# Layer 0 of a four-layer recurrent model: the capacity-routed experts run over lists of chosen tokens instead of over all tokens

### What does this kernel compute?

```python
s = L0_attn(xn)          # linear attention, layer norm, one gelu MLP (128-512-128), layer norm
g = silu(L0_ffn(xn))
x = x + s * g

def L0_ffn(x, router_w, router_b, w1, b1, w2, b2):     # E = 8 experts, 128-512-128
    scores = softmax(xf @ router_w + router_b, axis=-1)
    G, idx = top_k(scores.T, K)                        # K = 256 tokens for each expert
    toks = xf[idx]
    h1 = relu(einsum('ekh,ehf->ekf', toks, w1) + b1[:, None, :])
    eo = einsum('ekf,efh->ekh', h1, w2) + b2[:, None, :]
    contrib = (eo * G[..., None]).reshape(-1, h)
    return zeros_like(xf).at[idx.reshape(-1)].add(contrib)
```

### Which lines change?

Layer 0's experts no longer run over all tokens. While the linear attention runs, the normalised tokens are stored to DRAM (`xn_rows`) and a DRAM buffer of sums (`gated_sum`) is cleared. `choice` also loads all 8 experts' weights and biases. A new phase, `lists`, ranks each expert's 256 tokens, turns the ranks into lists of token numbers and gates by one-hot matmuls, lays the lists out by partition over a DRAM round trip, and issues 16 gathers of 128 rows. Behind norm0b, a new phase, `experts0`, runs each expert over its 256 gathered tokens and adds gate times output into `gated_sum` with 16 indirect DMAs that accumulate, in pairs, one expert after the other. `bias0` is gone, since the bias is added before the gate. `mix0` is written out without a loop and loads `gated_sum` block by block.

```diff
@@ -784,31 +784,31 @@
     with Scope(nc, phase) as s:
         sg = s.sb("sg", [P, 2, 512])
+        g_loaded = [s.sem(f"g_loaded{n}") for n in range(NB)]
         sg_ready, sg_free, mixed = map(s.sem, ("sg_ready", "sg_free", "mixed"))
         block = s.enter_context(nc.Block())
-        flat = lambda t, n: t[:, :, :].rearrange("p t d -> p (t d)")[:, bass.ts(n, 512)]
+        flat = lambda t, n: t[:, :, :].rearrange("p t d -> p (t d)")[:, n * 512:(n + 1) * 512]
+        @block.sync
+        def _(sp):
+            for n in range(NB):
+                sp.dma_start(m.G[:, n * TPB:(n + 1) * TPB, :], m.gated_sum[n * 512:(n + 1) * 512, :].rearrange("(t p) d -> p t d", p=P)).then_inc(g_loaded[n], 16)
         @block.scalar
         def _(act):
-            with act.Fori(0, NB // 2) as i:
-                for k in range(2):
-                    n = i * 2 + k
-
-                    act.wait_ge(sg_free, n + 1)
-                    act.activation(sg[:, k, :], flat(m.G, n), ACT.Silu).then_inc(sg_ready, 1)
+            for n in range(NB):
+                act.wait_ge(g_loaded[n], 16)
+                if n >= 2:
+                    act.wait_ge(sg_free, n - 1)
+                act.activation(sg[:, n % 2, :], flat(m.G, n), ACT.Silu).then_inc(sg_ready, 1)
         @block.vector
         def _(dve):
-            dve.sem_inc(sg_free, 2)
-            with dve.Fori(0, NB // 2) as i:
-                for k in range(2):
-                    n = i * 2 + k
-                    dve.wait_ge(sg_ready, n + 1)
-                    dve.tensor_tensor(sg[:, k, :], sg[:, k, :], flat(m.S, n), ALU.mult).then_inc(mixed, 1)
-                for k in range(2):
-                    n = i * 2 + k
-                    dve.wait_ge(mixed, n + 1)
-                    dve.tensor_tensor(flat(m.X, n), flat(m.X, n), sg[:, k, :], ALU.add).then_inc(sg_free, 1)
+            for n in range(NB):
+                dve.wait_ge(sg_ready, n + 1)
+                dve.tensor_tensor(sg[:, n % 2, :], sg[:, n % 2, :], flat(m.S, n), ALU.mult).then_inc(mixed, 1)
+                dve.wait_ge(mixed, n + 1)
+                dve.tensor_tensor(flat(m.X, n), flat(m.X, n), sg[:, n % 2, :], ALU.add).then_inc(sg_free, 1)
 def collect_mix_phase(nc, phase, m, rows, shared=None):
-def expert_choice_phase(nc, phase, m, n_experts, capacity):
+def expert_choice_phase(nc, phase, m, n_experts, capacity, mark, ahead):
@@ -925,7 +925,6 @@
     TRIED = 3
     with Scope(nc, phase) as s:
         score = s.sb("score", [P, NT, E])
-        mark = s.sb("mark", [P, NT, E])
         marks = s.sb("marks", [P, TRIED, NT, E])
         equal = s.sb("equal", [P, NT, E])
         within = s.sb("within", [P, NT, E])
@@ -946,6 +945,11 @@
         over = lambda x: x.unsqueeze(1).to_broadcast([P, NT, E])
         flat = lambda x: x[:, :, :].rearrange("p t e -> p (t e)")
+        @block.sync
+        def _(sp):
+            for to, of, sem in ahead:
+                sp.dma_start(to, of).then_inc(sem, 16)
         @block.scalar
         def _(act):
             act.wait_ge(exp_in, 1)
+def slot_lists_phase(nc, phase, m, mark, n_experts, token_of, share_of, picked, gathered):
+    E = n_experts
+    N, CHUNKS = 16, 4
+    PER = NT // CHUNKS
+    with Scope(nc, phase) as s:
+        total = s.sb("total", [P, NT, E])
+        sums = [s.sb(f"sums{k}", [P, NT, E]) for k in range(2)]
+        rank = s.sb("rank", [P, NT, E])
+        whole, high_i, low_i = (s.sb(x, [P, NT, E], I32) for x in ("whole", "high_i", "low_i"))
+        high, low = s.sb("high", [P, NT, E]), s.sb("low", [P, NT, E])
+        token_i, token = s.sb("token_i", [P, NT], I32), s.sb("token", [P, NT])
+        block_i, block = s.sb("block_i", [P, E, N], I32), s.sb("block", [P, 2, E, N])
+        is_high, is_low = s.sb("is_high", [P, NT, E, N]), s.sb("is_low", [P, NT, E, N])
+        named = s.sb("named", [P, NT, 2, E, N])
+        own = s.sb("own", [P, 2, E, N])
+        lists = s.sb("lists", [P, 2, N])
+        by_tile = s.sb("by_tile", [2 * N, P])
+        prefix, totals, summed, turned = (s.banks(x, 1)[0] for x in ("prefix", "totals", "summed", "turned"))
+        step, counted, numbered, one_hot, token_named, share_named, summed_ready, lists_ready, stored, loaded, turned_ready, listed = map(
+            s.sem, ("step", "counted", "numbered", "one_hot", "token_named", "share_named", "summed_ready", "lists_ready", "stored", "loaded", "turned_ready", "listed"))
+        blk = s.enter_context(nc.Block())
+        flat = lambda x: x[:, :, :].rearrange("p t e -> p (t e)")
+        MOST = NT * P // SLOTS
+        tiles = lambda c: slice(c * PER, (c + 1) * PER)
+        count = m.place[:, MOST:MOST + N].unsqueeze(1).to_broadcast([P, PER * E, N])
+        rows = lambda x, c: x[:, tiles(c), :, :].rearrange("p t e n -> p (t e) n")
+        wide = lambda x, c: x[:, tiles(c), :].rearrange("p t e -> p (t e)").unsqueeze(2).to_broadcast([P, PER * E, N])
+        @blk.tensor
+        def _(pe):
+            pe.matmul(totals[:, 0:NT * E], m.ones[:, :], flat(mark), start=True, stop=True).then_inc(counted, 1)
+            pe.matmul(prefix[:, 0:NT * E], m.before[:, :], flat(mark), start=True, stop=True).then_inc(counted, 1)
+            for c in range(CHUNKS):
+                pe.wait_ge(share_named, c + 1)
+                pe.wait_ge(token_named, c + 1)
+                for t in range(c * PER, (c + 1) * PER):
+                    last = pe.matmul(summed[:, 0:2 * E * N], is_high[:, t, :, :].rearrange("p e n -> p (e n)"), named[:, t, :, :, :].rearrange("p k e n -> p (k e n)"),
+                                     start=(t == 0), stop=(t == NT - 1))
+            last.then_inc(summed_ready, 1)
+            pe.wait_ge(loaded, 16)
+            pe.transpose(turned[:, 0:2 * N], by_tile[:, :], m.ident[0:2 * N, 0:2 * N]).then_inc(turned_ready, 1)
+        @blk.gpsimd
+        def _(pool):
+            pool.iota(token_i[:, :], pattern=[[P, NT]], base=0, channel_multiplier=1).then_inc(numbered, 1)
+            pool.iota(block_i[:, :, :], pattern=[[-N, E], [0, N]], base=0, channel_multiplier=1).then_inc(numbered, 1)
+            for c in range(CHUNKS):
+                pool.wait_ge(one_hot, c + 2)
+                pool.tensor_tensor(named[:, tiles(c), 0, :, :].rearrange("p t e n -> p t (e n)"), is_low[:, tiles(c), :, :].rearrange("p t e n -> p t (e n)"),
+                                   token[:, tiles(c)].unsqueeze(2).to_broadcast([P, PER, E * N]), ALU.mult).then_inc(token_named, 1)
+            pool.wait_ge(listed, 1)
+            for i in range(2 * E):
+                pool.indirect_dma_start(picked[:, i, :], None, m.xn_rows, bass.IndirectOffsetOnAxis(token_of[:, i:i + 1], 0)).then_inc(gathered[i], 16)
+        @blk.sync
+        def _(sp):
+            sp.wait_ge(lists_ready, 1)
+            sp.dma_start(m.lists.rearrange("k (p n) -> p k n", n=N), lists[:, :, :]).then_inc(stored, 16)
+            sp.wait_ge(stored, 16)
+            sp.dma_start(by_tile[:, :], m.lists.rearrange("k (i p) -> (k i) p", p=P)).then_inc(loaded, 16)
+        @blk.vector
+        def _(dve):
+            link = chained(dve, step)
+            dve.wait_ge(numbered, 2)
+            dve.tensor_copy(token[:, :], token_i[:, :]).then_inc(one_hot, 1)
+            link(dve.tensor_copy(block[:, 0, :, :], block_i[:, :, :]))
+            link(dve.tensor_scalar(block[:, 1, :, :], block[:, 0, :, :], float(N), None, ALU.is_lt))
+            link(dve.tensor_scalar(block[:, 0, :, :], block[:, 0, :, :], 0.0, None, ALU.is_ge))
+            link(dve.tensor_tensor(block[:, 0, :, :], block[:, 0, :, :], block[:, 1, :, :], ALU.mult))
+            link(dve.tensor_copy(block[:, 1, :, :], block[:, 0, :, :]))
+            dve.wait_ge(counted, 1)
+            link(dve.tensor_copy(flat(total), totals[:, 0:NT * E]))
+            link(dve.memset(sums[0][:, 0:1, :], 0.0))
+            link(dve.tensor_copy(sums[0][:, 1:, :], total[:, 0:NT - 1, :]))
+            for n, shift in enumerate((1, 2, 4, 8, 16)):
+                x, y = sums[n % 2], sums[(n + 1) % 2]
+                link(dve.tensor_tensor(y[:, shift:, :], x[:, shift:, :], x[:, 0:NT - shift, :], ALU.add))
+                link(dve.tensor_copy(y[:, 0:shift, :], x[:, 0:shift, :]))
+            dve.wait_ge(counted, 2)
+            link(dve.tensor_tensor(flat(rank), prefix[:, 0:NT * E], flat(sums[1]), ALU.add))
+            link(dve.scalar_tensor_tensor(out=rank[:, :, :], in0=rank[:, :, :], scalar=1.0, in1=mark[:, :, :], op0=ALU.add, op1=ALU.mult))
+            link(dve.tensor_scalar(rank[:, :, :], rank[:, :, :], -1.0, None, ALU.add))
+            link(dve.tensor_copy(whole[:, :, :], rank[:, :, :]))
+            link(dve.tensor_single_scalar(high_i[:, :, :], whole[:, :, :], 4, ALU.logical_shift_right))
+            link(dve.tensor_single_scalar(low_i[:, :, :], whole[:, :, :], N - 1, ALU.bitwise_and))
+            link(dve.tensor_copy(high[:, :, :], high_i[:, :, :]))
+            link(dve.tensor_copy(low[:, :, :], low_i[:, :, :]))
+            for c in range(CHUNKS):
```

(122 more changed lines are left out.)

### What did one profiled run look like?

How to read it: one execution, slowest core, us unless ns; L and a number is a source line. 1 busy time by engine, 2 the same in 40 slices (tenths; PEclk the granted TensorE clock), 3 DMA queues, 4 the chain that set the end, 5 groups by cost and what they waited for, 6 DMA issues and landing times. The chain is left out here.

```text
span 4385.3 us, 69311 instructions
## 1 busy us (share of the span) xinstructions
PE 3106.6 (71%) x23097; PEld 1956.3 (45%) x23097; DVE 2242.6 (51%) x4981; ACT 1383.8 (32%) x2575; POOL 996.9 (23%) x999
## 2 busy tenths in 40 slices
PE   6999616999943506792467399999883546599894
PEld 3555514677731405341134244444452335477563
DVE  4555573111147391698442766666225378411565
ACT  4444202333324000001233245555442332243332
POOL 0000000000000462200323055555241664000131
PEclk9999857999966557896689599999995778599997
DMA  5000000000000112000022200000121100002112
GB/s 189 1 1 0 1 4 5 15 10 10 5 0 3 40 38 39 1 0 0 4 66 59 50 9 9 9 9 9 50 59 48 38 2 1 11 16 109 28 46 75
DMA packets 132526, 116.90 MB, mean 27 GB/s; under 512 B 54874, under 2 KB 111929, under 8 KB 131564
## 3 DMA queue, kind: packets, MB, share of 16 engines
q1 hardware_dynamic: 119244, 88.84, 7.1%
q0 software_dynamic: 13088, 25.60, 1.8%
HBM read 67.62 MB, written 48.39 MB: 26 GB/s over the span
## 5 line engine op out<-in xcount | busy, mean ns | idle before, releaser
L2325 DVE CUSTOM_DVE_ANT_0 decayed_sd<-decayed_ring,decayed_decay 128x512 f32<-128x512 f32 x512 | 332.0, 688 | 184.2 <-PE decayed_ring L2182 184.2
L441 POOL DMA_INDIRECT rows_out<-experts_y,experts_tok x217 | 211.9, 976 | 651.0 <-DVE experts_y L535 447.5
L2307 ACT ACTIVATE decayed_pt<-decayed_ring 128x512 f32<-128x512 f32 x512 | 278.1, 595 | 242.3 <-PE decayed_ring L2202 242.3
L690 PEld LDWEIGHTS experts_down<-experts_w,experts_h 128*128 128x128 f32 x2048 | 263.9, 192 | 107.3 <-issue 103.7
L2182 PE MATMUL decayed_ring<-decayed_k,decayed_q_own 32*128 32x512 f32 x1024 | 289.6, 668 | 2.9 <-ACT decayed_k L2286 2.9
L758 DVE SCALAR_TENSOR_TENSOR L0c_G<-experts_down,all_gate,L0c_G 128x128 f32 x256 | 85.6, 351 | 371.4 <-PE experts_down L690 370.4
L724 ACT ACTIVATE experts_h<-experts_up,experts_w 128x512 f32<-128x512 f32 x256 | 175.9, 687 | 281.3 <-PE experts_up L679 279.9
L690 PE MATMUL experts_down<-experts_w,experts_h 128*128 128x128 f32 x2048 | 264.7, 275 | 0.0
L679 PE MATMUL experts_up<-all_XNT,experts_w 128*128 x512 | 259.0, 598 | 5.4 <-DMA experts_w<-in_L_experts 5.4
L1720 PE MATMUL fir_ps<-fir_padded,fir_diag 128*128 128x512 f32 x480 | 209.2, 598 | 25.0 <-POOL fir_diag L1694 25.0
L2129 POOL TENSOR_TENSOR decayed_near<-decayed_sd,decayed_top 128x512 f32<-128x512 f32 x128 | 133.7, 1045 | 273.7 <-DVE decayed_top L2325 273.7
(11 more groups left out here) (516 smaller groups left out, 6944.2 us busy)
## 6 DMA issues: line engine op xcount, KB each, us to landing
rows_in<-linear_zero SPq DMA_DIRECT2D x55, 264.0 KB, 3.9
experts_tok<-rows_in SPq DMA_DIRECT2D x217, 66.0 KB, 1.8
L3w_w<-in_L_experts SPq DMA_DIRECT2D x1, 6912.0 KB, 20.6
L3w_up_bias<-bias_rows SPq DMA_DIRECT2D x1, 4608.0 KB, 31.1
experts_w<-in_L_experts SPq DMA_DIRECT2D x8, 514.0 KB, 3.5
L1c_rows<-rows_out SPq DMA_DIRECT2D x16, 256.0 KB, 5.3
L2c_rows<-rows_out SPq DMA_DIRECT2D x16, 256.0 KB, 5.2
L3c_rows<-rows_out SPq DMA_DIRECT2D x16, 256.0 KB, 5.1
```

What stands on the lines that cost most here:

```text
L441: pool.indirect_dma_start(m.rows_out, bass.IndirectOffsetOnAxis(tok[:, q, P:P + 1].bitcast(U32), 0), y[:, q, :], None, bounds_check=2 * NT ...
L690: last = pe.matmul(down[b % 2][:, t * P:(t + 1) * P], h[:, b % 2, f, t * P:(t + 1) * P], w2, start=(f == 0 and t == 0), stop=(f == nf - 1) ...
L2307: act.activation(pt[:, y % 2, i, :], bank("far", 4 * y + i)[:, :], ACT.Exp).then_inc(exp_ready, 1)
L2325: dve.tensor_tensor_reduce(out=sd[:, x % 2, g, :], in0=bank("score", 4 * x + g)[:, :], in1=decay[:, qt, :], scale=1.0, scalar=-3.0e38, op0 ...
```

### How long did it take before?

| | |
|---|---|
| time, median of 3 runs | 4383.38 us (4374.59 to 4384.84) |
| the profiled execution's own time | 4387.07 us |
| its span in the trace | 4385.3 us |
| TensorE busy (matmul) | 3106.6 us, 71% |
| VectorE busy | 2242.6 us, 51% |
| ScalarE busy | 1383.8 us, 32% |
| GpSimd busy | 996.9 us, 23% |
| mean granted TensorE clock | 0.841 |

### What was expected?

TensorE was taken to bound the dense experts between norm0b and norm1. With 153 us in for 495 out, 342 us less, the kernel was put near 4040 us, between 3995 and 4090 (faster 0.96).

### Did it help?

New time over old: 0.916, so faster.

The kernel with the change takes 4014.51 us (median of 4 runs, 4003.78 to 4019.19) against 4382.93 us for the kernel before on the same chips. The ratio is 0.916, with a 95% interval of 0.914 to 0.918, so the change saves 368 us. The forecast was 4040 us, with 3995 to 4090 as its range.

A forecast was written before the change was run, and what follows sets the result against it.

The forecast's parts named there:

- What left the path: Between norm0b and norm1: with the lead of the bias part, about 495 us of the path go away.
- stores, clearing and weight loads hide: Stores and clearing hide in the attention, weight loads in choice, so they add nothing to the path.
- What came in: New work on the path: list phase 65 us, new experts 68, mixing 20; total 153 us.
- The list phase: After choice: chained operations 12 us, one-hot matmuls 30, reduction and two DMAs 7, gathers 16; sum 65 us.
- the reduction and the two DMAs: In the list phase: the reduction and two dependent DMAs through DRAM take 7 us.
- the one-hot part: List phase: 32 matmuls somewhat under 1.2 us each, against 4 us of VectorE in each of four chunks; 30 us.
- The gathers: End of the list phase: 16 gathers at 0.98 us each, 16 us, as the phase ends behind GpSimd.
- The new experts: Experts' stage behind norm0b: 68 us with fill and drain.
- TensorE's time per expert: New experts: about 7 us per expert while the clock is low; down matmuls 17 us at high clock, up likewise.
- The accumulating DMAs: New experts: 0.98 us issue each, about 2.3 to land, some 5 per expert, hidden if no dearer than plain stores.
- The mixing: mix0 stays near 17 us and gets a first load of 2 to 3 us: 20 us.
- The strongest way to end slower: Accumulating indirect DMA: a pair landing in 50 us, 8 in a row 400 us, kernel about 4400; slower 0.03.

### Why the prediction came out near the time, and which of its terms were off

**What left the path: right.** The forecast took 495 us for the bias part, the dense experts and the mixing. The traces say 499.1 us. The cause of the whole result is that TensorE no longer works on tokens that an expert did not choose: its down matmuls of layer 0 fell from 264.7 us to 17.3 us, and the stretch from norm0b to norm1 from 499.1 us to 69.6 us. TensorE bounded the dense stage, as this row of the kernel before shows (length, TensorE busy, then the other engines; its granted clock is the 1.00):

```profile
790.00:1238.00 448.00, 444.83 (x2546) 323.79 (x2544) 85.61 (x256) 174.84 (x254) 0.00 (x0) 1.00 0.02 7
```

With the dense experts run over half the tokens, the kernel before took 4158.14 us, and their stage lost 224.7 of its 448 us, so it is TensorE's and proportional to the rows. The rest of the kernel is neutral: norm1 to the end took 3131.2 us before and 3130.6 after. The forecast's claim that stores, clearing and weight loads hide came true as well: the part before choice took 516.4 us before and 514.5 after.

**What came in: 130 us against a forecast of 153.** With 23 us less in and 4 us more out, the 342 us of the forecast become 369, against the 368 us measured. Every term of what came in was forecast too long. Inside two of the terms errors of opposite sign met, and so part of the nearness is luck.

**The list phase, forecast 65 us, was 60.7.** Its parts were 9.3 us of chained operations (12 forecast), 24.3 us of one-hot work (30), 5.2 us for the reduction and the two DMAs (7), and 22 us for the gathers (16).

The forecast let TensorE set the one-hot part: 32 matmuls of somewhat under 1.2 us. That step failed. TensorE's granted clock was 0.50 (the low level of 1.2 GHz) in the first 4 us of them and 0.97 (the high level, 2.4 GHz) in the 15 us behind, so 8 matmuls took 3.7 us. The chunk of 5.1 us was VectorE's and GpSimd's. The forecast had 4 us of VectorE per chunk for three operations; two of them took 1.2 us and the third 2.80 us, most of it while GpSimd's ran. With GpSimd's product moved onto VectorE, all four took 1.22 us. GpSimd's operation starts 0.17 us into VectorE's `is_high` (617.87) and ends at 620.67; VectorE's next ends 1.08 us after that. The Trainium skill's page "SBUF — State Buffer", section "SBUF: two separate sides", says that VectorE and GpSimd share a pair of ports under an exclusive lock, which a VectorE operation with two SBUF inputs takes against a GpSimd operation that reads SBUF, and that the one that starts first keeps it for the whole instruction. By that rule the two run one after the other, and the trace agrees.

**The gathers, forecast 16 us bare on the path: right in kind, short in size.** Their issue took 19.9 us: 0.94 us each plus 0.30 us between them, which the forecast left out. Another 2 us passed before the next phase's first load. With the 16 gathers issued beside the MLP instead, the kernel took 3995.91 us, and the stretch they had stood in shrank by 22 us. So here the forecast was 6 us too short, which the rest of the list phase, 10 us too long, more than covered.

**The new experts, forecast 68 us, were 53.5. Two steps failed: TensorE's time per expert, and what hides what.** The forecast had TensorE at about 7 us per expert while its clock is low, and eight times 7 us is most of its 68. The size is about right for the low level: at the start of the stage the up matmuls of an expert took 3.78 us, and at its end the down ones 3.60 us. (Its own terms, 17 us of down and as much of up matmuls, doubled, make 8.5 us.) But TensorE's granted clock was 0.50 only in the first 4 us of the stage and 0.99 in the 23.6 us of unbroken work behind, so an expert took 3.73 us. That is the mis-sized term.

The accumulating DMAs, which the forecast hid behind TensorE at some 5 us per expert, took 5.37 us, near its number but now longer than TensorE's 3.73. So they were bare and set the pace. At 7 us TensorE would have covered even these 5.37; at 3.73 it would not have covered 5. The forecast's condition, hidden if accumulation is no dearer than a plain store, did not hold either: an accumulating indirect DMA took 1.54 us to issue and a plain one 0.96 us with all else equal, and the wait for the pair before to land was 2.0 us against 1.54 us. With two sums, so that this wait vanished, the stage took 44.2 us; with plain stores, at 3.76 us per pair, 40.7 us. Here lies the luck: with the clock right and the stores hidden, the forecast would have said about 42 us (eight times 3.73 and its own 12 us of fill and drain), and the bare chain brought the stage back to 53.5.

The Trainium skill's page "DMA: Bandwidth & Descriptors", section "Rules for kernel authors", says that an accumulating DMA reads its destination and writes it later, and that another write landing in between is lost, so one has to wait for the earlier DMA's semaphore. By that rule the wait can't simply be dropped with one sum. No run here shows a lost addition.

**The mixing, forecast 20 us, was 16.1.** The first load took 2.8 us, as forecast, and the 1.3 us of a table load of ScalarE lay beside it. The step that failed is that the mixing itself stays near 17 us: it took 13.3. In the kernel before, ScalarE loaded its table anew in each of the four passes of the loop, 1.28 us each on the path, as in this row:

```profile
1241.13 1.28 ACT L798 ACT_TABLE_LOAD   x1 [1.64 <-DVE all_X L811]
```

A pass over two blocks took 4.07 us. Written out without the loop, the mixing has one table load, and its later blocks ran at VectorE's 1.33 us each. No run tried the loop's end and the new order of the operations apart; by the rows the three loads that are gone make 3.8 us.

**The strongest way to end slower** was a pair of accumulating DMAs that takes 50 us to land. A pair took 5.4 us in all, so the accumulation was dearer than a store and still an order of magnitude away from that.

### What carries over to other kernels?

A TensorE-bound stage over all rows is worth what its rows cost (here 7.0 us per 512 rows and expert), and the price of working on lists is elsewhere: one-hot ranking, indirect DMAs and round trips. Size that price on GpSimd and the chain of DMAs first, with the gap between issues in it, and ask whether sums into one buffer force each DMA to wait for the last. Where a phase ends behind its slowest engine, put long runs of DMA issue into a phase in which GpSimd has nothing else to do; here that took 22 us off its stretch and 18.6 us off the kernel. Don't size a whole short stage by TensorE's low clock because the engine was idle ahead of it: here the granted clock was 0.50 for 4 us and 0.99 for the 23.6 us of unbroken work behind.

### What did the runs show of the hardware?

- Accumulation makes an indirect DMA of 128 rows dearer for the engine that issues it: 1.54 us instead of 0.96 us, and the time until the next pair may start 2.0 us instead of 1.54 us.
- A VectorE operation with two SBUF inputs and a GpSimd operation of the same kind ran beside each other only in name: both were recorded with 2.80 us, and VectorE alone needs 1.22 us. Splitting the work between the two engines made the one-hot part 1.7 us slower than leaving it all to VectorE (24.3 against 22.6 us, one trace each).
- A phase that ended in a run of gathers on GpSimd kept the next one waiting for more than their issue: its first load came 2.5 us after the last issue ended, where it came 0.5 us after the last operation without gathers.
- A table load of ScalarE stood in every pass of the mixing's loop, though every pass uses the same function: four of 1.28 us before, one in the mixing written out.
- TensorE's clock came back within a short stage and was lost in it again. Rows of the stage's stretches (length, busy times, then the granted clock as the number behind GpSimd's):

```profile
812.60:816.60 4.00, 3.82 (x11) 2.91 (x12) 0.00 (x0) 1.36 (x4) 0.00 (x0) 0.50 0.02 4
817.40:841.00 23.60, 23.60 (x162) 22.16 (x161) 5.84 (x20) 13.11 (x32) 12.14 (x8) 0.99 0.22 20
...
848.80:852.50 3.70, 3.60 (x16) 3.43 (x16) 0.81 (x3) 0.00 (x0) 2.85 (x2) 0.55 0.20 18
```

The first stretch is at the low level, 1.2 GHz; the second, without a gap, at the high one, 2.4 GHz. After waits of 1.5 and 3.3 us for the chain of DMAs the granted clock was 0.55, and the last expert's down matmuls took 3.60 us instead of 1.95. With two sums and without these waits the down matmuls of the last two experts together took 3.73 us. So the wait for the DMAs cost TensorE its clock as well, off the path here.
